# Scan kernel with a language-model tower: transposed rows in two alternating buffers, shifted jobs of the second pair, gathers two per group, and the reciprocal root begun by ScalarE

### What is the reference?

```python
# x: 64 x 128 token ids; DIM 1024, RANK 16, STATE 16
h = lora_down[x] @ lora_up                      # rank-16 embedding
xn = layernorm(h)                               # eps 1e-5
xp = xn @ xp_w.T
dt_in, B, C = xp[..., :32], xp[..., 32:48], xp[..., 48:]
dt = softplus(dt_in @ dt_w.T + dt_b)
dA = exp(dt[..., None] * A);  dBx = dt[..., None] * B[:, :, None, :] * xn[..., None]
h_t = dA_t * h_{t-1} + dBx_t                    # over 128 steps, per (channel, state)
y_t = sum_n h_t[n] * C_t[n]
h = h + y + D * xn
h = h + ffn(layernorm(h))                       # one 1024 x 1024 product in fp8 steps
```

### Which lines change?

The transposed rows get two buffers, chosen by the group's parity, and the copy between `et_next` and `et` goes. The jobs of each group's second pair (the first that runs inside the group) move one to three units later, and so do some neighbours. GpSimd gathers two rows in each of 14 groups in place of four in each of 7, with a semaphore for each receiving group. The reciprocal root was a power on GpSimd with a Newton step; now ScalarE makes a first value by Ln and Exp, and GpSimd does the Newton step.

```diff
-CHAIN = 14
+CHAIN = 11
-PE_X = {6: 1, 23: 2, 37: 3, 49: 4}
-PE_U = {8: 1, 25: 2, 39: 3, 51: 4}
-PE_E, PE_G, PE_R, PE_C, PE_B = 14, 16, 28, 30, 54
+PE_X = {7: 1, 23: 2, 37: 3, 49: 4}
+PE_U = {11: 1, 25: 2, 39: 3, 51: 4}
+PE_E, PE_G, PE_R, PE_C, PE_B = 15, 17, 28, 30, 54
-ACT_UT = {6: 1, 14: 2, 21: 3, 27: 4}
+ACT_UT = {7: 1, 14: 2, 21: 3, 27: 4}
-DVE_MAX = {4: 1, 21: 2, 35: 3, 47: 4}
-DVE_UX = {6: 1, 23: 2, 37: 3, 49: 4}
-DVE_VAR = 16
+DVE_MAX = {5: 1, 21: 2, 35: 3, 47: 4}
+DVE_UX = {9: 1, 23: 2, 37: 3, 49: 4}
+DVE_VAR = 17
-POOL_GATHER = {1: 0, 2: 1, 5: 2, 6: 3}
+POOL_GATHER = {2: 0, 6: 1}
...
-        etn = sb("et_next", [STACK + 3, 2, GT], BF16)
-        et = sb("et", [STACK + 3, 2, GT], BF16)
+        ets = sb("ets", [STACK + 3, 2, 2, GT], BF16)
+        et = lambda g: ets[:, g % 2, :, :]
...
+        rows_late = {g: sem(f"rows_late{g}") for g in range(PROLOGUE_ROWS // GB, GROUPS)}
...
                 pool.wait_ge(var_ready, ahead + 1)
-                nc.gpsimd.tensor_tensor(var[:, 0, :], var[:, 1, :], eps[:, :], ALU.add).then_inc(pool_chain, 1)
+                nc.gpsimd.tensor_tensor(var[:, 2, :], var[:, 1, :], var[:, 1, :], ALU.mult).then_inc(pool_chain, 1)
                 pool.wait_ge(pool_chain, at + 1)
-                nc.gpsimd.tensor_tensor(var[:, 1, :], var[:, 0, :], mhalf[:, :], ALU.pow).then_inc(pool_chain, 1)
+                nc.gpsimd.tensor_tensor(var[:, 0, :], var[:, 2, :], var[:, 3, :], ALU.mult).then_inc(pool_chain, 1)
...
-                    if gi in POOL_GATHER and PROLOGUE_ROWS + g * GB < BATCH:
-                        gather(PROLOGUE_ROWS + g * GB + POOL_GATHER[gi], rows_late)
+                    if gi in POOL_GATHER and PROLOGUE_ROWS + 2 * g < BATCH:
+                        b = PROLOGUE_ROWS + 2 * g + POOL_GATHER[gi]
+                        gather(b, rows_late[b // GB])
...
                 if i == 0:
                     act.wait_ge(e_full, ahead + 1)
-                    act.wait_ge(b_full, ahead)
-                    act.wait_ge(et_ok, ahead)
+                    if ahead >= 2:
+                        act.wait_ge(res_done, (ahead - 1) * KT)
...
                 act.wait_ge(vsum_ok, ahead + 1)
-                nc.scalar.activation(var[:, 1, :], vsum[:, :], ACT.Relu).then_inc(var_ready, 1)
+                nc.scalar.activation(var[:, 0, :], vsum[:, :], ACT.Relu).then_inc(var_a, 1)
+                act.wait_ge(var_a, ahead + 1)
+                nc.scalar.activation(var[:, 2, :], var[:, 0, :], ACT.Ln, bias=eps[:, 0:1]).then_inc(var_b, 1)
+                nc.scalar.activation(var[:, 3, :], var[:, 0, :], ACT.Identity, bias=meps[:, 0:1], scale=-0.5)
+                act.wait_ge(var_b, ahead + 1)
+                nc.scalar.activation(var[:, 1, :], var[:, 2, :], ACT.Exp, scale=-0.5).then_inc(var_ready, 1)
...
-            def et_turn(g):
-
-                act.wait_ge(et1_ready, g + 1)
-                if not static(g, 0):
-                    act.wait_ge(res_done, g * KT)
-                nc.scalar.activation(et[:, :, :], etn[:, :, :], ACT.Copy).then_inc(et_ok, 1)
...
-                if k == 0:
-                    pe.wait_ge(et_ok, g + 1)
-                    if g == 0:
-                        pe.wait_ge(wq_ok, KT)
+                if g == 0 and k == 0:
+                    pe.wait_ge(wq_ok, KT)
```

More of the change, by code:

```diff
@@ L58 @@
 NDA, NHS = 4, 8
-CHAIN = 14
+CHAIN = 11
 PE_Z = {2: 1, 19: 2, 33: 3, 45: 4}
-PE_X = {6: 1, 23: 2, 37: 3, 49: 4}
-PE_U = {8: 1, 25: 2, 39: 3, 51: 4}
-PE_E, PE_G, PE_R, PE_C, PE_B = 14, 16, 28, 30, 54
+PE_X = {7: 1, 23: 2, 37: 3, 49: 4}
+PE_U = {11: 1, 25: 2, 39: 3, 51: 4}
+PE_E, PE_G, PE_R, PE_C, PE_B = 15, 17, 28, 30, 54
 ACT_SP = {2: 1, 10: 2, 17: 3, 23: 4}
-ACT_UT = {6: 1, 14: 2, 21: 3, 27: 4}
-ACT_ROWS, ACT_ET, ACT_E, ACT_VAR, ACT_R, ACT_C = 4, 3, 8, 10, 15, 16
+ACT_UT = {7: 1, 14: 2, 21: 3, 27: 4}
+ACT_ROWS, ACT_E, ACT_VAR, ACT_R, ACT_C = 4, 8, 10, 15, 16
 ACT_Y = {1: 6, 5: 7, 9: 0, 13: 1, 17: 2, 21: 3, 25: 4, 29: 5}
 ACT_STATS = {5: 0, 6: 1, 7: 2, 8: 3}
-DVE_MAX = {4: 1, 21: 2, 35: 3, 47: 4}
-DVE_UX = {6: 1, 23: 2, 37: 3, 49: 4}
-DVE_VAR = 16
+DVE_MAX = {5: 1, 21: 2, 35: 3, 47: 4}
+DVE_UX = {9: 1, 23: 2, 37: 3, 49: 4}
+DVE_VAR = 17
 DVE_FAR = {10: 0, 11: 1, 12: 2, 13: 3}
 SETUP_ROWS, PROLOGUE_ROWS = 20, 36
-POOL_GATHER = {1: 0, 2: 1, 5: 2, 6: 3}
+POOL_GATHER = {2: 0, 6: 1}
 ACT_B = 29
@@ L284, in scan_stage @@
         var = sb("var", [P, 5, GB], FP32)
-        mhalf = sb("mhalf", [P, GB], FP32)
+        meps = sb("meps", [P, 1], FP32)
         c15 = sb("c15", [P, GB], FP32)
@@ L309, in scan_stage @@
         yp = pb("yp", [P, 2, GT], FP32)
-        names = ("da_ready v_full scanned p_ready r_done y_read z_full sp_a sp_b sp_ready dt_ready x_full ux_ready "
+        names = ("da_ready v_full scanned p_ready r_done y_read z_full var_a var_b sp_a sp_b sp_ready dt_ready x_full ux_ready "
                  "u_full ut_ready est_ready e_full et0_ready g_full var_ready r_full et1_ready c_full ct_ready b_full "
-                 "diag_ready et_ok res_done c_stored h2_stored mean_ready sq_ready far_done zero_ok eg_ok dve_chain1 "
-                 "const_ok wscaled wq_ok id_ok vsum_ok b_ready id2_ok rows_ok rows_mid rows_late").split()
-        (da_ready, v_full, scanned, p_ready, r_done, y_read, z_full, sp_a, sp_b, sp_ready, dt_ready, x_full, ux_ready,
+                 "diag_ready res_done c_stored h2_stored mean_ready sq_ready far_done zero_ok eg_ok dve_chain1 "
+                 "const_ok wscaled wq_ok id_ok vsum_ok b_ready id2_ok rows_ok rows_mid").split()
+        (da_ready, v_full, scanned, p_ready, r_done, y_read, z_full, var_a, var_b, sp_a, sp_b, sp_ready, dt_ready, x_full, ux_ready,
          u_full, ut_ready, est_ready, e_full, et0_ready, g_full, var_ready, r_full, et1_ready, c_full, ct_ready, b_full,
-         diag_ready, et_ok, res_done, c_stored, h2_stored, mean_ready, sq_ready, far_done, zero_ok, eg_ok, dve_chain,
-         const_ok, wscaled, wq_ok, id_ok, vsum_ok, b_ready, id2_ok, rows_ok, rows_mid, rows_late) = (sem(n) for n in names)
+         diag_ready, res_done, c_stored, h2_stored, mean_ready, sq_ready, far_done, zero_ok, eg_ok, dve_chain,
+         const_ok, wscaled, wq_ok, id_ok, vsum_ok, b_ready, id2_ok, rows_ok, rows_mid) = (sem(n) for n in names)
         pool_chain, gathered, eraw = (s[n] for n in ("pool_chain", "gathered", "eraw"))
         c_loaded = [sem(f"c_loaded{c}") for c in range(NQ)]
+        rows_late = {g: sem(f"rows_late{g}") for g in range(PROLOGUE_ROWS // GB, GROUPS)}
         block = ctx.enter_context(nc.Block())
@@ L391, in rstd_job @@
                 pool.wait_ge(var_ready, ahead + 1)
-                nc.gpsimd.tensor_tensor(var[:, 0, :], var[:, 1, :], eps[:, :], ALU.add).then_inc(pool_chain, 1)
+                nc.gpsimd.tensor_tensor(var[:, 2, :], var[:, 1, :], var[:, 1, :], ALU.mult).then_inc(pool_chain, 1)
                 pool.wait_ge(pool_chain, at + 1)
-                nc.gpsimd.tensor_tensor(var[:, 1, :], var[:, 0, :], mhalf[:, :], ALU.pow).then_inc(pool_chain, 1)
+                nc.gpsimd.tensor_tensor(var[:, 0, :], var[:, 2, :], var[:, 3, :], ALU.mult).then_inc(pool_chain, 1)
                 pool.wait_ge(pool_chain, at + 2)
-                nc.gpsimd.tensor_tensor(var[:, 2, :], var[:, 1, :], var[:, 1, :], ALU.mult).then_inc(pool_chain, 1)
+                nc.gpsimd.tensor_tensor(var[:, 2, :], var[:, 0, :], c15[:, :], ALU.add).then_inc(pool_chain, 1)
                 pool.wait_ge(pool_chain, at + 3)
-                nc.gpsimd.tensor_tensor(var[:, 3, :], var[:, 2, :], var[:, 0, :], ALU.mult).then_inc(pool_chain, 1)
+                nc.gpsimd.tensor_tensor(var[:, 4, :], var[:, 2, :], var[:, 1, :], ALU.mult).then_inc(pool_chain, 1)
                 pool.wait_ge(pool_chain, at + 4)
[L400 to L405, removed]
                 nc.gpsimd.tensor_tensor(esc[:, :, :], ecur[:, :, :], var[:, 4, :].unsqueeze(2).to_broadcast([P, GB, RANK]),
                                         ALU.mult).then_inc(pool_chain, 1)
-                pool.wait_ge(pool_chain, at + 8)
+                pool.wait_ge(pool_chain, at + 5)
                 pool.wait_ge(r_full, ahead)
-                split(esc[:, :, :], 1, ahead, 11)
+                split(esc[:, :, :], 1, ahead, 8)
             def cmul(g, gi):
@@ L432, in body @@
                         rstd_job(g + 1)
-            nc.gpsimd.memset(mhalf[:, :], -0.5)
+            nc.gpsimd.memset(meps[:, :], -0.5 * EPS)
             nc.gpsimd.memset(one[:, :], 1.0)
@@ L476, in rows_out @@
                     act.wait_ge(rows_mid, 16 * (PROLOGUE_ROWS - SETUP_ROWS))
-                if ahead == PROLOGUE_ROWS // GB:
-                    act.wait_ge(rows_late, 16 * (BATCH - PROLOGUE_ROWS))
+                if ahead >= PROLOGUE_ROWS // GB:
+                    act.wait_ge(rows_late[ahead], 16 * GB)
                 nc.scalar.activation(ecur[:, :, :], eraw[:, bass.ds(ahead * GB, GB), :], ACT.Copy).then_inc(rows_ok, 1)
@@ L484, in et_out @@
                     act.wait_ge(e_full, ahead + 1)
```

(43 more changed lines are left out.)

### What does the profiler show before the change?

One profiled execution on the slowest core, in us unless ns is written; L12 is line 12 of the kernel. 1 busy time (PEld: TensorE's weight loads), 2 busy tenths in 40 slices (PEclk: granted clock), 3 DMA queues, 4 the chain that ended last, 5 costly groups with the idle time before them and its releaser, 6 DMA issues. The chain is left out here.

```text
span 2870.2 us, 49383 instructions
## 1 busy us (share of the span) xinstructions
PE 2643.1 (92%) x20084; PEld 1889.2 (66%) x20114; DVE 2752.7 (96%) x1591; ACT 2246.0 (78%) x3970; POOL 2614.7 (91%) x907
## 2 busy tenths in 40 slices
PE   3798999999998999999999989899999999996999
PEld 1576767767676767677666767676767767673554
DVE  6999999999999999999999999999999999997998
ACT  4668796978788787969787887878796978756886
POOL 6799999999999999999999999999999999894564
PEclk9999999999999999999999999999999999997999
DMA  6002020201001020202010110202020201005776
GB/s 146 1 2 89 2 89 2 85 6 60 31 19 72 2 89 2 89 2 89 2 60 31 45 45 2 89 2 89 2 89 2 88 2 60 30 1 206 270 271 228
DMA packets 43731, 178.41 MB, mean 62 GB/s; under 512 B 7208, under 2 KB 9008, under 8 KB 35312
## 3 DMA queue, kind: packets, MB, share of 16 engines
q1 hardware_dynamic: 30480, 138.97, 12.8%
q10 hardware_dynamic: 10976, 35.75, 3.7%
q0 software_dynamic: 2048, 0.53, 0.6%
HBM read 106.53 MB, written 67.63 MB: 61 GB/s over the span
## 5 line engine op out<-in xcount | busy, mean ns | idle before, releaser
L419 POOL TENSOR_TENSOR s_hs<-s_hs,cbc 128x2048 f32<-128x2048 f32 x512 | 2313.0, 4559 | 78.5 <-DVE s_hs L826 75.2
L826 DVE TENSOR_TENSOR_SCAN s_hs<-da,slot 128x1024 f32<-128x1024 f32 x1024 | 2254.8, 2265 | 24.9 <-PE slot L656 18.6
L518 ACT ACTIVATE da<-dtt,s_aneg 128x508 f32<-128x508 f32 x2048 | 1284.2, 706 | 28.9 <-DVE s_hs L826 27.0
L656 PE MATMUL slot<-diag,u_tok 64*128 64x256 f32 x8192 | 1175.0, 406 | 101.0 <-DVE s_hs L826 94.9
L687 PE MATMUL yp<-s_ident,s_hs 128*128 128x128 f32 x8192 | 1123.0, 281 | 9.6 <-POOL s_hs L419 8.6
L687 PEld LDWEIGHTS yp<-s_ident,s_hs 128*128 128x128 f32 x8192 | 888.0, 142 | 308.2 <-issue 255.6
L656 PEld LDWEIGHTS slot<-diag,u_tok 64*128 64x128 f32 x8192 | 715.6, 188 | 376.0 <-DVE s_hs L826 187.8
L454 ACT ACTIVATE ez<-pp,knee 128x1024 f32<-128x1024 f32 x64 | 71.0, 1109 | 248.9 <-PE pp L695 248.9
L980 POOL TENSOR_TENSOR h_bias<-h_in,bias 128x1024 f32<-128x1024 f32 x64 | 150.1, 2347 | 120.9 <-DVE o L1117 97.1
L538 ACT ACTIVATE diag<-id,bmat 128x64 f32<-128x64 f32 x960 | 234.9, 334 | 0.0
L1055 PE MATMUL acc<-s_wq,qt 128*128 128x512 bf16 x994 | 231.0, 381 | 1.7 <-issue 0.2
(11 more groups left out here) (152 smaller groups left out, 1327.2 us busy)
## 6 DMA issues: line engine op xcount, KB each, us to landing
cbc<-c_scratch SPq DMA_DIRECT2D x64, 1024.0 KB, 4.6
h_scratch<-h2o SPq DMA_DIRECT2D x16, 2048.0 KB, 6.7
out_h<-o SPq DMA_DIRECT2D x63, 512.0 KB, 2.9
h_in<-h_scratch ACTq DMA_DIRECT2D x60, 512.0 KB, 3.9
s_hs<-in_ffn_wT ACTq DMA_DIRECT2D x8, 512.0 KB, 9.2
h_in<-h_scratch SPq DMA_DIRECT2D x4, 512.0 KB, 5.2
s_eraw<-in_lora_down,s_idx POOLq DMA_INDIRECT x64, 4.3
s_wst<-part SPq DMA_DIRECT2D x6, 129.5 KB
```

The lines of the kernel that those rows point to most:

```text
L419: nc.gpsimd.tensor_tensor(h, h, cbc[:, 4 * n:4 * n + 4, :].rearrange("p n (b t) -> p b n t", b=GB), ALU.mult).then_inc(p_ready, 1)
L518: m = nc.scalar.activation(da[:, gi % NDA, :, i, 1:SEQ], dtt[:, (k // 2) % 2, k % 2, :].rearrange("p (b t) -> p b t", b=GB)[:, :, 1:SEQ], ...
L656: m = nc.tensor.matmul(to[:, :, half * HALF:(half + 1) * HALF], ut[rows, (k // 2) % 2, 2 * pr + half, (k % 2) * P:(k % 2 + 1) * P], diag[r ...
L826: nc.vector.tensor_tensor_scan(hs[:, u % NHS, :], da[:, (u // 2) % NDA, 2 * (u % 2):2 * (u % 2) + 2, :, :].rearrange("p b n t -> p (b n t) ...
```

### How fast was the old version?

| what | value |
|---|---|
| median of three runs | 2871.24 us |
| profiled execution, its own time | 2872.03 us |
| span of the profile | 2870.2 us |
| VectorE busy | 2752.7 us (96%) |
| TensorE matmul busy | 2643.1 us (92%) |
| GpSimd busy | 2614.7 us (91%) |
| ScalarE busy | 2246.0 us (78%) |
| L826, scans on VectorE | 1024 of 2265 ns |
| L419, products on GpSimd | 512 of 4559 ns |

### What happened to the run time?

Faster: a run takes 0.97% less time than it did.

The kernel with the change has a median of 2842.98 us (2842.28 to 2845.23, four runs), the kernel before one of 2871.11 us beside it; the ratio is 0.9903, 95% interval 0.9887 to 0.9918. The profiled execution has a span of 2840.6 us against 2870.2 us.

A forecast was written before the change was run, and what follows sets the result against it. VectorE, busy 143.00 of 145 us, was taken to set the pace, so only its idle time could return: nearly all of 22.8 us from two chains plus some 6 us of slot waits, 28 us, giving 2843 us, range 2831 to 2859.

The forecast's parts named there:

- VectorE sets the pace, and only its idle time can be won: Scan stage: VectorE busy 143.00 of 145 us; only its waits of 18.6, 12.2 and 10.6 us can be given back.
- The copy holds TensorE 2.7 us per group and its removal frees what stands behind: First residual, just ahead of x_job: the copy into et holds TensorE 10.8 us in about four groups; two buffers remove it.
- dt_max one unit later: Second pair's dt_max, moved one unit, gets more than the 0.8 us it lacked at most; nearly all its 10.6 us goes.
- Some 6 us: Scans waiting for PSUM slots: a bit under half of 13.8 us returns, since residuals and extra TensorE jobs still delay slots.
- 4.8 us left out as start-up: The longest of VectorE's PSUM slot waits, taken as start-up and not counted among the 13.8 us that could shrink.
- This secures the gain and adds little: Fewer early gathers and the shorter root chain keep GpSimd, at 143 of 145 us, from becoming the next limit; little gain.
- the chains of dt_max and u_mul: VectorE's waits of dt_max for the softplus and u_mul for x_job: nearly all of their 22.8 us expected to go.
- The other side: Second pair's u_job at unit 11 holds TensorE or ScalarE; VectorE waits 3 us more in 15 groups; slower chance 0.04.

### Why was the prediction right, and which of its steps were not?

**The main cause.** The two alternating buffers make most of the gain: with them alone the kernel took 2851.35 us in place of 2871.27, 19.9 of 28.1 us. The rest is GpSimd's shorter list: with buffers, spread gathers and the shorter root, and every job at its old unit, it took 2840.53 us, where the whole change takes 2842.98 us (ratios to the kernel before 0.9897 and 0.9903, their intervals overlap). The later jobs of the second pair give nothing in this kernel. Within GpSimd's part no run separates the gathers from the root.

| kernel | time, us | slot wait | u_mul | dt_max | h2_far |
|---|---|---|---|---|---|
| before | 2871.27 | 18.6 | 12.2 | 10.6 | 2.7 |
| buffers alone | 2851.35 | 10.4 | 1.1 | 10.6 | 0.9 |
| later jobs alone | 2875.82 | 50.6 | 1.1 | 0.8 | 0.3 |
| GpSimd's part alone | 2865.23 | 14.1 | 10.9 | 10.6 | 2.1 |
| buffers and later jobs | 2853.68 | 12.8 | 1.1 | 0.8 | 13.8 |
| buffers and GpSimd's part | 2840.53 | 2.0 | 1.1 | 10.6 | 0.3 |
| all, u_mul's chain back | 2843.56 | 5.0 | 1.1 | 0.8 | 13.8 |
| all | 2842.98 | 4.9 | 1.1 | 0.8 | 13.8 |

The last four columns are VectorE's waits in us over a profiled run: scans for their PSUM slot, u_mul for x_job, dt_max for the softplus, and h2_far, the maximum over a sequence's squares, for ScalarE. Beside the two kernels of 2840.53 and 2843.56 us the kernel before took 2870.29 us, beside the last one 2871.11, beside the others 2871.27.

**VectorE sets the pace, and only its idle time can be won: right.** Slot waits, u_mul, dt_max and h2_far together fell from 44.1 to 20.6 us, VectorE's busy time by 4.3 us; 23.5 + 4.3 = 27.8 us, and the profiled spans differ by 29.6, the medians by 28.1. Why the busy time fell stays open. GpSimd's busy share alone would have misled: it was busy for 142.96 of 145 us in an early stretch, and with GpSimd's part alone relieved the kernel gained 6.0 us, most of it in the first group.

**The copy holds TensorE 2.7 us per group and its removal frees what stands behind: right, and it carried more than I gave it.** I credited the u_mul wait to the buffers and to u_mul's later unit together. The buffers alone took it from 12.2 to 1.1 us. The later unit alone took it away too and made the kernel 4.5 us slower: u_mul and its wait had stood where TensorE was late, and without them the next scan met the hold at its slot, up to 2.8 us per group and 50.6 us of slot waits in place of 18.6.

**"dt_max one unit later" as a gain of about 10 us: wrong.** The wait went (10.6 to 0.8 us) and the time did not. ScalarE works without a gap from the softplus at the group's start to the fourth pair of sums, 1012.30 to 1041.2 us in one group. VectorE, no longer held at dt_max for some 0.66 us, is that much earlier at its fourth maximum and waits 0.92 us there: h2_far rose from 0.9 to 13.8 us between the buffers alone and the buffers with later jobs, and the time from 2851.35 to 2853.68. u_out's later place has no part in it: with u_mul's chain put back and dt_max still late, h2_far waited the same 13.8 us and the kernel took 2843.56 us. The forecast weighed the two ends of each chain and not the engine between them, which had no slack.

The new wait also has a price. After the fourth maximum TensorE stands 2.04 us until a slot is free, where it stands 1.49 us with buffers, GpSimd's part and every job at its old unit. In 6 of the 15 groups with that gap TensorE then runs slower, and in those six, and no other behind the first group, VectorE waits 0.6 to 0.7 us for a slot:

```profile
424.66 1.56 PE L647 MATMUL slot<-diag,u_tok 64*128 64x256 f32 x8 [2.04 <-DVE s_hs L817]
426.16 1.97 PE L676 MATMUL yp<-s_ident,s_hs 128*128 128x128 f32 x8
428.05 1.41 PE L647 MATMUL slot<-diag,u_tok 64*128 64x256 f32 x8
...
429.51 2.29 DVE L817 TENSOR_TENSOR_SCAN s_hs<-da,slot 128x1024 f32<-128x1024 f32 x1 [0.64 <-PE slot L647]
```

With the shorter gap TensorE runs slower in no group and no slot wait is left behind the first group; that kernel is 2 to 3 us faster than the two with dt_max late.

**"Some 6 us" of slot waits, and 4.8 us left out as start-up: too little.** They fell by 13.7 us. The 4.8 us was no start-up cost. In the first group GpSimd was behind with its products, among its extra work the gathers and the root; in the kernel before TensorE waited 3.97 us for one product, and VectorE 4.83 us for the slot. With GpSimd's part alone, the slot waits of the first 230 us fell from 6.6 to 2.1 us. The reason given for leaving more than half of the rest, that residuals and other extra jobs on TensorE would still delay slots, did not hold: with buffers and GpSimd's part, and the same residuals, no slot wait is left behind 230 us.

**"This secures the gain and adds little": wrong for GpSimd's part.** It is worth 6.0 us alone and 10.7 us on top of buffers and later jobs (2853.68 to 2842.98 us). With less waiting on VectorE the early groups, with their four gathers, come to GpSimd's limit: between 230 and 1250 us TensorE waited 0.2 us for GpSimd's products in the kernel before and 7.2 us with the buffers alone, and 3.9 us of VectorE's slot waits lay there and none between 1250 and 2400; with the gathers spread and the root shortened as well, none of these waits is left in either stretch. So the relief of an engine with little slack was worth almost nothing in those groups before the other part came, and 4 us after.

**The number.** 2843 us forecast, 2842.98 measured: that the likeliest time was met so closely is luck, since errors cancelled. Too little was given to slots (by 7.7 us) and to VectorE's busy time (4.3); the new wait of 11.1 us at h2_far was not foreseen, and the chains of dt_max and u_mul gave 20.9 of their 22.8 us.

**The other side** (the later u_job holding an engine, 2894 us) did not come; its like showed only where the later jobs stood without the buffers.

### What carries over to other kernels?

In this kernel a wait of the engine that sets the pace was won only where nothing behind it was already late: follow the list of the engine that released it to its next gap, and if there is none before the next meeting point, the wait will stand there again. When a copy serves only to free a buffer, two buffers by turns remove the copy, the wait for it and what that wait holds up. Test a bundle by taking one part out as well as by putting one part in: here GpSimd's part was worth 6 us alone and 10.7 us at the end, and the later jobs cost 4.5 us alone and gave nothing at the end.

### What did the runs show of the hardware that was not expected?

A short hold can cost more than its length. In the kernel before, over the stretch after the 2.71 us in which TensorE stood for the copy, the granted clock (the number before the last two) was 0.54, and later in the same group 1.00:

```profile
1033.00:1036.40 3.40, 3.28 (x18) 2.62 (x18) 2.32 (x2) 3.40 (x8) 3.19 (x3) 0.54 0.07 2
1055.00:1057.00 2.00, 1.57 (x20) 1.42 (x18) 2.00 (x2) 1.58 (x3) 1.59 (x2) 1.00 0.00 0
```

That is close to the lower of its two levels, 1.2 GHz of 2.4. Eight transposes took 1.91 us there and 1.09 us at full clock, and the two products of x_job 0.83 us in place of 0.60. It is not so in every group: such slow transposes or slot inputs follow in 11 of the 15 groups with this hold, and not in the other four. In the changed kernel the same division shows after equal gaps of 2.04 us, at 424.66 and at 270.01 us:

```profile
424.60:428.00 3.40, 3.34 (x16) 2.44 (x16) 3.40 (x2) 3.40 (x7) 2.40 (x3) 0.59 0.09 2
270.00:273.40 3.40, 3.39 (x26) 2.53 (x27) 3.40 (x2) 3.40 (x7) 2.40 (x3) 1.00 0.07 7
```

So the length of the gap alone does not settle it in these runs. The first group's wait for GpSimd shows the lower clock too (TensorE's instructions, start, length, idle before):

```profile
144.00 1.97 PE L687 MATMUL yp<-s_ident,s_hs 128*128 128x128 f32 x8 [3.97 <-POOL s_hs L419]
145.90 2.08 PE L656 MATMUL slot<-diag,u_tok 64*128 64x256 f32 x8
147.91 1.44 PE L687 MATMUL yp<-s_ident,s_hs 128*128 128x128 f32 x8
149.28 1.13 PE L656 MATMUL slot<-diag,u_tok 64*128 64x256 f32 x8
```

Inputs for a slot took 2.08 us at the lower clock (0.50 from 144 to 148 us) and 1.13 us when it was back, so part of VectorE's wait of 4.83 us for that slot is TensorE's slow restart. The Trainium skill says in "TensorE: Matmul & The Clock Gate", section "What's actually happening", that the array's clock is halved after idleness and restored under work. The trace agrees where the clock fell, with 0.54 after 2.71 us without a matmul and 1.00 again from 1036.4 us on.

A power on GpSimd over 128 by 4 elements took 1049 ns, a product of the same shape 200 ns; ScalarE's added operations, Ln, the scaling and Exp, took 297, 281 and 189 ns. With the power replaced by ScalarE's part, the small chain ahead of the split took 1.1 us (132.75 to 133.86 us) in the first group, in place of 2.8 us (134.42 to 137.24 us).
